# One four-block transformer kernel: another setup order, paired row maxima, one scan per tile, and a second norm factor taken from the first norm's variance

**Profiler page.** How to read it: one execution, slowest core, us unless ns; L and a number is a source line. 1 busy time by engine, 2 the same in 40 slices (tenths; PEclk the granted TensorE clock), 3 DMA queues, 4 the chain that set the end, 5 groups by cost and what they waited for, 6 DMA issues and landing times.

```text
span 2055.6 us, 75135 instructions
## 1 busy us (share of the span) xinstructions
PE 1837.9 (89%) x29791; PEld 1262.0 (61%) x29791; DVE 1532.8 (75%) x3870; ACT 1204.3 (59%) x2845; POOL 975.1 (47%) x2998
## 2 busy tenths in 40 slices
PE   5858999999999999999999999999999999999875
PEld 3525566666666666666666666666666666666653
DVE  4767778777777778777777778777777778777555
ACT  3626666566665666566665666566666666566621
POOL 1001235555555555555555555555555555555542
PEclk8879999999999999999999999999999999999975
DMA  7301111111111111111111111111111111111000
GB/s 191 98 17 32 39 39 39 43 41 42 36 46 38 44 39 42 41 43 41 38 46 38 44 40 42 42 43 42 36 47 38 44 39 42 40 44 27 18 24 21
DMA packets 138230, 89.83 MB, mean 44 GB/s; under 512 B 19748, under 2 KB 137560, under 8 KB 137880
## 3 DMA queue, kind: packets, MB, share of 16 engines
q1 hardware_dynamic: 137880, 85.03, 15.3%
HBM read 29.67 MB, written 16.78 MB: 23 GB/s over the span
## 4 chain that ended last, share of the span: by engine, by line
PE 48%; DVE 19%; issue 6%; POOL 5%; ACT 3%; DVEq 0%; POOLq 0%; ACTq 0%
PE gen_bank L722 10%; PE gen_bank L820 7%; DVE nmax L1230 7%; PE value_bank L684 6%; PE score_bank L642 6%; PE max_bank L670 5%; DVE stats L1157 5%; PE gate_bank L716 3%; PE gate_bank L700 2%; PE gen_bank L542 2%; POOL total L1492 2%; PE gen_bank L777 2%; ACT probs L951 2%; DVE meanvar L1160 1%; DVE x L1164 1%
## 5 line engine op out<-in xcount | busy, mean ns | idle before, releaser
L1230 DVE TENSOR_REDUCE nmax<-max_bank 128x1 f32<-128x512 f32 x1024 | 655.8, 682 | 196.2 <-PE max_bank L672 194.0
L951 ACT ACTIVATE probs<-score_bank 128x512 f32<-128x512 f32 x1024 | 594.1, 596 | 323.8 <-PE score_bank L642 322.1
L642 PE MATMUL score_bank<-qaug,kaug 98*128 98x512 bf16 x1024 | 380.2, 385 | 2.5 <-ACT probs L951 2.0
L684 PE MATMUL value_bank<-probs,vaug 128*32 128x128 f32 x8192 | 331.2, 280 | 0.0
L1491 POOL TENSOR_TENSOR diff<-gates 128x16 f32<-128x16 f32 x472 | 123.7, 262 | 358.3 <-ACT gates L956 352.1
L684 PEld LDWEIGHTS value_bank<-probs,vaug 128*32 128x32 f32 x8192 | 193.1, 109 | 163.3 <-issue 114.9
L722 PE MATMUL gen_bank<-w2T,hT 128*128 128x256 f32 x1024 | 248.9, 386 | 0.0
L670 PE MATMUL max_bank<-kaug,qaug 64*128 64x512 bf16 x512 | 201.1, 393 | 47.4 <-DVE nmax L1230 39.0
L722 PEld LDWEIGHTS gen_bank<-w2T,hT 128*128 128x128 f32 x1024 | 189.6, 190 | 35.6 <-issue 13.8
L716 PE MATMUL gate_bank<-hseq,ghT 128*32 128x16 f32 x11328 | 172.3, 183 | 39.5 <-POOL hseq L1496 39.3
L716 PEld LDWEIGHTS gate_bank<-hseq,ghT 128*32 128x32 f32 x11328 | 160.5, 112 | 67.8 <-POOL hseq L1496 66.4
(11 more groups left out here) (224 smaller groups left out, 3017.7 us busy)
## 6 DMA issues: line engine op xcount, KB each, us to landing
qstage<-qpiece SPq DMA_DIRECT2D x384, 64.0 KB
lowstage<-qpiece SPq DMA_DIRECT2D x192, 64.0 KB
xt<-in_L_attn_x SPq DMA_DIRECT2D x64, 128.0 KB
xk<-in_L_attn_x SPq DMA_DIRECT2D x16, 512.0 KB, 5.5
residual<-x2s SPq DMA_DIRECT2D x64, 128.0 KB
x2f<-residual SPq DMA_DIRECT2D x64, 128.0 KB
out<-x SPq DMA_DIRECT2D x64, 128.0 KB
raw<-in_L_ffn_W SPq DMA_DIRECT2D x2, 1024.0 KB, 7.5
```

What stands on the lines that cost most here:

```text
L642: pe.matmul(score_bank[t % 2][:, :], kaug[0:AUG, 4 * r + u, tt * P:(tt + 1) * P], qaug[:, r, u, :, :].rearrange("p h s -> p (h s)"), start ...
L684: last = pe.matmul(value_bank[32 * g:32 * g + 32, :].rearrange("p (k t) -> p k t", k=HG)[:, :, uv * BLOCK_POS:(uv + 1) * BLOCK_POS], vaug[ ...
L951: act.activation(probs[:, t % 4, :], score_bank[t % 2][:, :], ACT.Exp).then_inc(exp_done, 1)
L1230: dve.tensor_reduce(nmax[:, (r + lead) % 2, at:at + 1], max_bank[i][:, :], AX_X, ALU.max, negate=True).then_inc(max_taken, 1)
```

**Old kernel.**

| what | value |
|---|---|
| time, median of 3 | 2052.53 us (2049.47 to 2056.94) |
| time of the profiled execution | 2057.34 us |
| its span in the profile | 2055.6 us |
| busy: TensorE, VectorE, ScalarE, GpSimd | 89%, 75%, 59%, 47% |
| granted TensorE clock, mean | 0.967 |

**Computes.**

```python
def _layernorm(x, axis=-1, eps=1e-05):
    m = jnp.mean(x, axis=axis, keepdims=True)
    v = jnp.var(x, axis=axis, keepdims=True)
    return (x - m) / jnp.sqrt(v + eps)
...
# attention, B, S, D = 16, 512, 256, 16 heads of 16, one shared key and value head
q = (x @ w_q.T).reshape(B, S, N_HEADS, dk)
k = x @ w_k.T
v = x @ w_v.T
scores = jnp.einsum('bshd,btd->bhst', q, k) * softmax_scale[0]
attn = jax.nn.softmax(scores, axis=-1)
...
# first FFN (W1, W2 made ternary)
h = jnp.einsum('bsd,fd->bsf', x, _ternary(W1)) + b1
h = jax.nn.gelu(h, approximate=False)
out = jnp.einsum('bsf,df->bsd', h, _ternary(W2)) + b2
...
# second attention: state space sum, then a gated recurrence over the 512 positions
xn = (x - mu) * jax.lax.rsqrt(var + LN_EPS) * norm_g + norm_b
B_all = jnp.einsum('bsd,nd->bsn', xn, B_w) + B_b
A_pow = A[None, :] ** powers
A_safe = jnp.maximum(A_pow, 1e-08)
states = A_pow[None] * jnp.cumsum(B_all / A_safe[None], axis=1)
ssm_out = jnp.einsum('bsn,dn->bsd', states, C_w) + C_b
h_last, cfc_seq = jax.lax.scan(step, h0, jnp.swapaxes(ssm_out, 0, 1))
layer_out = x + cfc_out @ out_w.T + out_b
...
# last FFN: blocks of 32 quantised to FP6, then xd @ wd.T + bias
...
x = _layernorm(x + _L0_attn_ref(...), axis=-1)
x = _layernorm(x + _L0_ffn_ref(...), axis=-1)
x = _layernorm(x + _L1_attn_ref(...), axis=-1)
x = _layernorm(x + _L1_ffn_ref(...), axis=-1)
```

**Modification.**

1. Setup: the loads are issued in another order. `xk` of sequences 2 and 3 move ahead, `xk` of sequences 4 and 5 are loaded as soon as their buffers are free, ahead of (4) or right behind (5) the moves of the first tile's queries; W1 goes ahead of both. The first four tiles' `x` are no longer waited for one by one. The second and third tiles' transposes and queries are spread over three sequences; the query copies on VectorE move from sequences 2 and 6 to 4 and 10.
2. One VectorE reduce takes the maxima of both banks of a pair (128 x 2 x 512) instead of one reduce per bank.
3. One scan over 128 elements with a 0 at the start of each group replaces four scans of 32 and a copy of the carry; a small add puts the carry in.
4. The norm of `x2` no longer has statistics of its own. From the variance v of the norm before, with factor f = (v + eps)^-1/2, GpSimd computes f (f*f*v + eps)^-1/2 and VectorE applies that to `x2r`. GpSimd does two instructions fewer in tick 5 and five more in tick 1.

```diff
-        max_bank = [bank("max_bank0"), bank("max_bank1")]
+        max_banks = ctx.enter_context(nc.psum_tensor("max_banks", [P, 2, 512], F32))
+        max_bank = [max_banks[:, 0, :], max_banks[:, 1, :]]
         score_bank = [bank("score_bank0"), bank("score_bank1")]
...
                 c, r = divmod(m, R)
-                sp.dma_start(xt[:, m % XR, :], x[r * GROUP:(r + 1) * GROUP, c * BLOCK_POS:(c + 1) * BLOCK_POS, :]).then_inc(x_loaded, 16)
+                sp.dma_start(xt[:, m % XR, :], x[r * GROUP:(r + 1) * GROUP, c * BLOCK_POS:(c + 1) * BLOCK_POS, :]).then_inc(x_loaded if m else x_first, 16)
...
                                  w_out[m * P:(m + 1) * P, k * P:(k + 1) * P].rearrange("p (h d) -> p h d", d=DK)).then_inc(loaded["o"], 16)
-            load_keys_x(2)
+            load_keys_x(3)
             sp.dma_start(raw_b[:, :], B_w).then_inc(loaded["b"], 16)
             sp.dma_start(raw_ow[:, :, :], out_w.rearrange("(m p) e -> p m e", p=P)).then_inc(loaded["ow"], 16)
-            load_keys_x(3)
             sp.dma_start(raw_f[:, :, :], ffn_w.rearrange("(m p) e -> p m e", p=P)).then_inc(loaded["f"], 16)
+            sp.dma_start(raw_1[:, :, :], W1.rearrange("(f p) e -> p f e", p=P)).then_inc(loaded["w1"], 16)
+            for m in range(1, 4):
+                load_x(m)
+            wait(sp, xk_turned, 1)
+            load_keys_x(XK)
             move_queries(0)
-            sp.dma_start(raw_1[:, :, :], W1.rearrange("(f p) e -> p f e", p=P)).then_inc(loaded["w1"], 16)
+            wait(sp, xk_turned, 2)
+            load_keys_x(XK + 1)
             sp.dma_start(raw_2[:, :, :], W2.rearrange("(m p) f -> p m f", p=P)).then_inc(loaded["w2"], 16)
...
                 sp.dma_start(row[:, :], v.rearrange("(a n) -> a n", a=1).partition_broadcast(P)).then_inc(loaded["bcast"], 16)
-            sp.wait_ge(x_loaded, 32)
-            load_x(2)
-            sp.wait_ge(x_loaded, 48)
-            load_x(3)
-
-            for b in range(XK, B):
+
+            for b in range(XK + 2, B):
                 wait(sp, xk_turned, b - XK + 1)
                 load_keys_x(b)
-                if b == XK + 3:
+                if b == XK + 4:
                     move_queries(1)
...
                 wait(pe, emptied[1], use(1, "XT", m))
-                pe.wait_ge(x_loaded, 16 * (m + 1))
+                if m == 0:
+                    pe.wait_ge(x_first, 16)
+                else:
+                    pe.wait_ge(x_loaded, 16 * max(m, 3))
                 for k in range(KT):
...
                     wait(pe, xk_copied, KT * (b - 1) + k + 1)
+                    if k == 1 and b - 2 in range(SECOND, SECOND + 3):
+                        pe.wait_ge(emptied[1], b - 2 - SECOND + 3)
                     for t in range(TT):
...
                 turn_group(2 + b)
-                if b == SECOND:
+                if b in range(SECOND, SECOND + 3):
                     pe.wait_ge(xk_copied, KT * (b + 2))
-                    turn_x(1)
-                    make_queries(1)
-                    turn_x(2)
-                    pe.wait_ge(emptied[1], 5)
+                    if b == SECOND:
+                        turn_x(1)
+                    elif b == SECOND + 1:
+                        make_queries(1)
+                    else:
+                        turn_x(2)
                 if b == 10:
...
                         pe.wait_ge(k_repeated, 16 * (m + 1))
-                wait(pe, max_taken, TICKS * m + 4 * um + 2 * i)
+                wait(pe, max_taken, TICKS // 2 * m + 2 * um + i)
                 pe.matmul(max_bank[0][:, :], qaug[0:HALF, m % R, um, 4 * i:4 * i + 4, :].rearrange("p h s -> p (h s)"),
-                          kaug[0:HALF, 4 * (m % R) + um, :], start=True, stop=True, tile_position=(0, 0)).then_inc(max_scores, 1)
+                          kaug[0:HALF, 4 * (m % R) + um, :], start=True, stop=True, tile_position=(0, 0))
                 pe.matmul(max_bank[1][:, :], qlow[HALF:P, m % 2, um, 4 * i:4 * i + 4, :].rearrange("p h s -> p (h s)"),
...
                     copy_x(1)
+                if b == SECOND + 1:
                     first_piece(1)
+                if b == SECOND + 2:
                     copy_x(2)
...
             dve.memset(hseq[:, :, :, :], 0.0).then_inc(const_made, 1)
-            dve.memset(carry[:, :, :], 0.0).then_inc(const_made, 1)
+            dve.memset(csum[:, :, :, :], 0.0).then_inc(const_made, 1)
+            dve.memset(go_on[:, :, :], 1.0).then_inc(go_on_made, 1)
+            dve.wait_ge(go_on_made, 1)
+            dve.memset(go_on[:, :, 0:1], 0.0).then_inc(go_on_made, 1)
+            dve.wait_ge(go_on_made, 2)
             dve.memset(vaug[:, :, :, :], 1.0).then_inc(ones_set, 1)
...
                                          in1=kres[0:SPLIT, :], op0=ALU.mult, op1=ALU.add).then_inc(k_step, 1)
-                if b == SECOND:
+                if b == SECOND + 1:
                     rest_piece(1)
                 setup_part(b)
-                if b in (2, 6):
-                    order_queries((b - 2) // 4)
+                if b in (4, 10):
+                    order_queries((b - 4) // 6)
             assert made[0] == DVE_SETUP, made[0]
...
                 dve.tensor_scalar(dst[:, :], src[:, :], meanvar[:, i, 0:1], rstd[:, i:i + 1], ALU.subtract, ALU.mult).then_inc(ln_done[i], 1)
+
+            def normalise_again(m):
+
+                dve.wait_ge(factor_step, 6 * m + 6)
+                dve.tensor_scalar(xn[:, :], x2r[:, :], meanvar[:, LN2, 0:1], rstd[:, LNI:LNI + 1], ALU.subtract, ALU.mult).then_inc(ln_done[LNI], 1)
...
                 cm, rm = divmod(m, R)
-                for g in range(GROUP):
-                    dve.tensor_tensor_scan(csum[:, g, :], ones[:, 0:BLOCK_POS], bs[:, g, :], carry[:, rm, g:g + 1],
-                                           ALU.mult, ALU.add).then_inc(ssm_step, 1)
-                dve.wait_ge(ssm_step, 6 * m + 4)
-                dve.tensor_copy(carry[:, rm, :], csum[:, :, BLOCK_POS - 1:BLOCK_POS].rearrange("p g o -> p (g o)")).then_inc(ssm_step, 1)
-                dve.tensor_tensor(states[:, cm % 2:cm % 2 + 1, :, rm * GROUP:(rm + 1) * GROUP].rearrange("p a s g -> p g (a s)"), csum[:, :, :],
+                dve.tensor_tensor(bs[:, :, 0:1], bs[:, :, 0:1], csum[:, rm, :, BLOCK_POS - 1:BLOCK_POS], ALU.add).then_inc(ssm_step, 1)
+                dve.wait_ge(ssm_step, 3 * m + 1)
+                flat = lambda a: a.rearrange("p g s -> p (g s)")
+                dve.tensor_tensor_scan(flat(csum[:, rm, :, :]), flat(go_on[:, :, :]), flat(bs[:, :, :]), 0.0, ALU.mult, ALU.add).then_inc(ssm_step, 1)
+                dve.wait_ge(ssm_step, 3 * m + 2)
+                dve.tensor_tensor(states[:, cm % 2:cm % 2 + 1, :, rm * GROUP:(rm + 1) * GROUP].rearrange("p a s g -> p g (a s)"), csum[:, rm, :, :],
                                   now(apow, cm), ALU.mult).then_inc(ssm_step, 1)
-                dve.wait_ge(ssm_step, 6 * m + 6)
+                dve.wait_ge(ssm_step, 3 * m + 3)
...
                         lead = 1 if u < 3 else 2
-                        for i in range(2):
-                            at = 4 * um + tt // 2 + 2 * i
-                            dve.wait_ge(max_scores, TICKS * m + 4 * um + tt + i + 1)
-                            dve.tensor_reduce(nmax[:, (r + lead) % 2, at:at + 1], max_bank[i][:, :],
-                                              AX_X, ALU.max, negate=True).then_inc(max_taken, 1)
+                        at = 4 * um + tt // 2
+                        dve.wait_ge(max_scores, TICKS // 2 * m + 2 * um + tt // 2 + 1)
+                        dve.tensor_reduce(nmax[:, (r + lead) % 2, at:at + 3:2], max_banks[:, :, :], AX_X, ALU.max, negate=True).then_inc(max_taken, 1)
...
                         ln_second(LN2, m, x2r, x2)
-                        dve.wait_ge(ln_done[LN2], m + 1)
-                        ln_first(LNI, m, x2, None)
                     m = mine("XN", "SSM")
...
                             dve.wait_ge(filled[1], use(1, "TURNX", m - 1) + 1)
-                        ln_second(LNI, m, x2, xn)
+                        normalise_again(m)
                     m = mine("LN1", "FFN")
...
+            def both_factors(m):
+
+                pool.wait_ge(ln_stats[LN2], 2 * m + 2)
+                settle(pool)
+                at = 6 * m
+                var, inv = meanvar[:, LN2, 1:2], rstd[:, LN2:LN2 + 1]
+                pool.tensor_scalar(veps[:, LN2:LN2 + 1], var, LN_EPS, None, ALU.add).then_inc(factor_step, 1)
+                pool.wait_ge(factor_step, at + 1)
+                pool.tensor_tensor(inv, veps[:, LN2:LN2 + 1], neg_half[:, :], ALU.pow).then_inc(ln_rstd[LN2], 1)
+                pool.wait_ge(ln_rstd[LN2], m + 1)
+                pool.tensor_tensor(square[:, :], inv, inv, ALU.mult).then_inc(factor_step, 1)
+                pool.wait_ge(factor_step, at + 2)
+                pool.tensor_tensor(square[:, :], square[:, :], var, ALU.mult).then_inc(factor_step, 1)
+                pool.wait_ge(factor_step, at + 3)
```

(44 more changed lines are left out.)

**After the run.** New time over old: 0.9867, so faster.

The kernel after takes 2027.03 us (median of 4, 2025.98 to 2027.93), beside 2054.74 us (median of 4, 2049.47 to 2058.55) for the kernel before, timed together with it. The ratio is 0.9867, with a 95% interval of 0.9842 to 0.9892, so 27 us are gained. The profiled execution has a span of 2025.9 us at a mean granted clock of 0.971.

A forecast was written before the change was run, and what follows sets the result against it. The prediction took TensorE, about 93% busy in a 28.9 us tile, as the steady bound and a load as the setup's. Setup 13 us plus steady pipeline 18 minus GpSimd's 3 gave 28 us gained, so 2025 us, range 2003 to 2047.

The forecast's parts named there:

- the steady pipeline: Tiles after the start: less VectorE work shortens TensorE's wait for the maxima, 0.3 us a tile, 18 us over about 60 tiles.
- The setup (forecast 13 us): Before the first tiles: earlier load of the fifth key sequence's input returns about 11 of 14.3 us, the granted clock 2 us.
- the wait of TensorE for the maxima: Steady tiles: the only part of VectorE's saving on the path, 10.2 us in 28 tiles, 0.36 us each.
- The recurrence's wait: Steady tiles: TensorE's wait for the recurrence, 17.3 us in 28 tiles, was to stay.
- The charge for GpSimd: GpSimd, tick 1: five more dependent instructions, about 1.9 us, eat 1.8 us of slack; 0.05 us a tile, 3 us off.
- the way to a slower kernel: GpSimd's chain delays the recurrence 0.8 us in every tile: 50 us against 31 gained, 2072 us; chance of slower 0.08.
- The step that failed: Steady tiles: some 1.5 us of VectorE work goes per tile, but only TensorE's wait for the maxima is on the path.
- merging two reduces saves little: VectorE, each tile: a pair of reduces takes only 1.26 us together, so one instruction saves perhaps 0.1 us.

**Why the prediction was right.**

The forecast was 2025 us in 2003 to 2047 us, and the kernel took 2027.03 us. The total was right, in part by luck: the 18 us that it gave to the steady pipeline are close to the 19 us measured there, but they come from another part of the change and from two waits where the prediction had one.

**The main cause.** The measured gain of 27 us has two sources. The earlier loads of the setup give 10 to 11 us: the kernel before with the new order of loads alone took 0.9952 of its time, with the whole new setup 0.9946. The paired reduce gives about 19 us: undone in the changed kernel, the ratio to before rises from 0.9867 to 0.9958, and added to the new setup alone, it falls from 0.9946 to 0.9854. The single scan and the shared norm factor give no gain that can be measured: the kernel with the new setup and the paired reduce alone took 0.9854 of the time before.

**The setup (forecast 13 us).** The prediction said that TensorE stands still for 14.30 us for a load that waits in SyncE's queue behind the moves of the first queries and both ternary weights, and that 11 us of it and 2 us of a low clock would come back. SyncE's timeline before shows 5.8 us for those moves and 3.7 us for weights and bias rows; the largest part, 8.5 us, went to two loads of `x` that each waited for the one before, which the prediction leaves to its words "and more". In the trace after the change the pause is 7.33 us, so 7 us of it came back, not 11; the granted clock in the 20 us behind the pause rose from 0.71 to 0.87. Up to the first score matmul the trace gained 12.6 us, while the timed runs with the new setup alone gained 11 us (7 to 15). The size holds, though its split was off: less from the pause, more from what followed it. The load was issued 12.9 us earlier but TensorE started 6.8 us later behind the issue (12.6 instead of 5.7 us), with the DMA engines 84% busy from 20 to 40 us, 82% before; which of the other transfers cost it that time was not tried.

**The steady pipeline (forecast 18 us).** The prediction took some 1.5 us of work from VectorE in each tile and expected that the wait of TensorE for the maxima, 0.36 us a tile, would nearly go, whatever the part that the work was taken from. The work went (1.2 us a tile: 76 us over 64 tiles) and the wait fell only to 0.24 us. With the statistics of the second norm back on VectorE (0.61 us a tile) the kernel took 0.9843 of the time before, no more than the whole change. The trace tells why: the statistics lie ahead of a place at which VectorE waits for TensorE anyway, and work removed there turns into idle time. With the removal VectorE stands idle for 0.70 us before the reduce of the fifth tick. What is on the path begins behind that: TensorE's pair of matmuls, a reduce, the sums and statistics of two norms, the next reduce, and the pair of matmuls that waits for it. From the first of these pairs to the last it is 5.15 us before and 5.03 us after, and the first reduce begins 0.44 us behind its pair before and 0.43 us after, so the removed statistics did not hold it up. Two reduces lie on the path, and the 0.12 us that went are two times the 0.06 us which a paired reduce saves where the two engines only take turns (1.99 to 1.93 us a pair). The path in the kernel before and then in the kernel after:

```profile
1005.57 0.39 PE L670 MATMUL max_bank<-kaug,qaug 64*128 64x512 bf16 x1
...
1006.01 1.27 DVE L1230 TENSOR_REDUCE nmax<-max_bank 128x1 f32<-128x512 f32 x2
...
1010.72 0.39 PE L670 MATMUL max_bank<-kaug,qaug 64*128 64x512 bf16 x1 [0.36 <-DVE nmax L1230]
```

```profile
1014.68 0.39 PE L682 MATMUL max_banks<-kaug,qaug 64*128 64x512 bf16 x1
...
1015.11 1.23 DVE L1252 TENSOR_REDUCE nmax<-max_banks 128x2 f32<-128x1024 f32 x1 [0.70 <-PE max_banks L684]
...
1016.25 0.41 DVE L1288 SCALAR_TENSOR_TENSOR x3r<-x2f,gen_bank 128x256 f32<-128x256 f32 x1
...
1018.47 1.19 DVE L1252 TENSOR_REDUCE nmax<-max_banks 128x2 f32<-128x1024 f32 x1
...
1019.71 0.39 PE L682 MATMUL max_banks<-kaug,qaug 64*128 64x512 bf16 x1 [0.24 <-DVE nmax L1252]
```

**The recurrence's wait (forecast to stay at 17.3 us in 28 tiles).** It fell to 14.5 us, 0.64 to 0.52 us a tile, and so gave as much as the wait for the maxima. It follows the paired reduce as well: in the traces of all four kernels with it this wait is 0.51 or 0.52 us, in those of all four without it 0.64 us. Here VectorE's two bf16 copies of the queries and GpSimd's step of the recurrence run at the same time. First the kernel before, then the kernel after, both engines in one tile:

```profile
1012.54 0.42 DVE L1052 COPY qlow<-lowstage 64x1024 bf16<-64x1024 bf16 x1
...
1012.63 0.41 POOL L1491 TENSOR_TENSOR diff<-gates 128x16 f32<-128x16 f32 x1 [1.87 <-ACT gates L956]
...
1012.99 0.69 DVE L1054 COPY qaug<-qstage 96x2048 bf16<-96x2048 bf16 x1
1013.00 0.75 POOL L1492 TENSOR_TENSOR total<-gates 128x16 f32<-128x16 f32 x1
...
1014.16 0.22 POOL L1496 TENSOR_TENSOR hseq<-total,mixed 128x16 f32<-128x16 f32 x1
```

```profile
1021.62 0.22 POOL L1528 TENSOR_TENSOR diff<-gates 128x16 f32<-128x16 f32 x1 [1.61 <-ACT gates L970]
1021.70 0.42 DVE L1070 COPY qlow<-lowstage 64x1024 bf16<-64x1024 bf16 x1
...
1021.80 0.40 POOL L1529 TENSOR_TENSOR total<-gates 128x16 f32<-128x16 f32 x1
...
1022.16 0.69 DVE L1072 COPY qaug<-qstage 96x2048 bf16<-96x2048 bf16 x1
1022.16 0.76 POOL L1531 TENSOR_TENSOR mixed<-gates,diff 128x16 f32<-128x16 f32 x1
...
1023.00 0.25 POOL L1533 TENSOR_TENSOR hseq<-total,mixed 128x16 f32<-128x16 f32 x1
```

A GpSimd instruction that falls on a copy ends just behind that copy: `diff` at 1013.04 and the first copy at 1012.96, `total` at 1013.75 and the second copy at 1013.68. After the change GpSimd begins 0.08 us ahead of the first copy instead of 0.09 us behind it, `diff` is through in 0.22 us, and the step takes 1.63 instead of 1.75 us. The Trainium skill, SBUF — State Buffer, section "SBUF: two separate sides", calls the port pair that VectorE and GpSimd share an exclusive lock held for a whole instruction; by that rule the GpSimd instruction that comes second ends behind the copy, and the traces agree, with 0.07 to 0.08 us between the two ends. They do not show the reverse: the copy that began 0.08 us behind `diff` took 0.42 us, as it did before. That this shift is what the 0.12 us are made of is read from the traces; no run moved the copies by themselves.

**The charge for GpSimd (forecast 3 us, and the way to a slower kernel).** The prediction took off 0.05 us in every tile, because five more instructions in a row would use up the recurrence's slack of 1.8 us. In the steady tile they took 1.7 us (1011.53 to 1013.28), near the 1.9 us forecast; 0.3 us of slack was left and TensorE did not wait. The charge came at the two ends of the pipeline. There the step starts right behind the chain, and TensorE waits for it, once for 0.92 us at 272 us; from 241 to 323 us its waits for `hseq` are 2.7 us against 0.8 us with the second norm's own statistics back, in the last tiles 7.3 against 5.1 us. From the fifth `x2r` to the seventh the three traced kernels with the shared factor took 56.0 to 56.5 us, the five without it 53.9 to 54.3 us. Over all 63 tiles scan and shared factor together cost 1.5 us in the traces beside the paired reduce (1775.9 against 1774.4 us) and 3.9 us without it (1795.6 against 1791.7 us). The timed runs do not resolve this (0.9867 with them, 0.9854 without). So the size of 3 us was about right and its place was wrong; the slower case of 0.8 us in every tile did not come.

In sum, the forecast 13 + 18 - 3 met 11 + 19 and a loss of 1.5 to 3.9 us by the traces, beside 27 us measured for all. The step that failed is that only the wait of TensorE for the maxima is on the path and that any work taken from VectorE shortens it. A second wait moved as well, and in the steady tiles only the paired reduce had a hand in either. The prediction held that merging two reduces saves little, perhaps 0.1 us, and looked for the gain elsewhere. A merge does save only 0.06 us, but it lies on the path: two of the eight reduces of a tile stand between the last place at which VectorE waits for TensorE and the result that TensorE waits for.

**What to carry to other kernels.**

Work taken from an engine counts only between the last place at which it waits for the bound engine and the result that this engine waits for; look for the idle time in front of each instruction, not for the largest piece of busy time. Here 0.06 us twice a tile on that path counted, and 0.61 us a tile in front of a wait did not. Slack read in a steady tile need not hold at the start and the end of a pipeline: here a chain that was hidden in a tile of 28.6 us was waited for in the shorter tiles at both ends. In a setup, the order of one queue's loads is a schedule of its own, and a pause of TensorE cost its own length and then the lower clock behind it.

**What the runs showed of the hardware.**

- A reduce of 128 x 1024 float32 from PSUM took 1219 ns, one of 128 x 512 took 682 ns, and two of these in a row 1.26 to 1.29 us. Going by the durations of single ones, a pair would save 145 ns (2 x 682 - 1219); it saved 40 to 70. The Trainium skill, VectorE: DVE Perf Modes, section "The TRN2 errata", gives a VectorE operation that reads PSUM 120 cycles plus one per element at 0.96 GHz. By an estimate from these figures that is 658 and 1192 ns, near the 682 and 1219 ns measured, and 125 ns for each instruction saved; in these traces the second of two waiting reduces hides about half of it or more.
- A scan of 128 elements took 797 ns and one of 32 took 350 ns, which is (797 - 350) / 96 = 4.7 ns an element; four short ones in a row took 1.16 us, plus 0.17 us for the copy of the carry, against 0.17 + 0.80 us with the add.
- In the 20 us behind its pause TensorE's granted clock was 0.71 with a pause of 14.30 us and 0.87 with one of 7.33 us. Right behind the pause TensorE ran at the lower of its two levels, 1.2 of 2.4 GHz, in both kernels: eight transposes took 1.97 us, and 1.04 us once the clock was back, and the group of four 128 x 512 matmuls took 3.36 us before and 3.54 us after, and 1.88 us once the clock was back.
- A GpSimd instruction on 128 x 16 elements took 0.22 us alone and 0.40 to 0.76 us where a bf16 copy on VectorE (0.42 or 0.69 us) ran beside it.
